# Two seven-product levels in the down product, scans in the gate groups, dt broadcast by DMA

### What is the reference?

```python
xn = _layernorm(x, axis=-1)
# branch 1
xp = jnp.einsum('btd,ed->bte', xn, W_in)
dt = jax.nn.softplus(jnp.einsum('btd,hd->bth', xp, W_dt) + b_dt)   # 32 heads
a = jnp.exp(dt[..., None] * -jnp.exp(log_A))                       # (b, t, 32, 64)
ys[t] = a[t] * ys[t - 1] + xp[t]                                   # the scan
y1 = jnp.einsum('btd,ed->bte', ys, W_out)
# branch 2
gate = jax.nn.silu((xn @ w_gate) * s_gate)
up = (xn @ w_up) * s_up
y2 = ((gate * up) @ w_down) * s_down
out = x + y1 + y2
```

### What was edited?

- Down takes two levels of seven products: 7 outer times 7 inner products of 4 tiles with 16 matmuls each. Its 49 F operands are made in the gate groups (inner sums after every second group, outer sums after every fourth) and stored in f16; four of the seven outer weight operands are made from int8 slices in the gate groups, one slice in each group, and stored to a scratch tensor; the other three are cast by the DMA. The inner weight sums stay in down.
- A gate group takes gate and up of 128 columns together in another seven-product form, with chained sums that accumulate in PSUM after a copy by ScalarE.
- The front writes x by W_in and dt to scratch tensors. 48 scans of 768 steps move into gate groups 2 to 49; the dt rows are broadcast to the lanes by a DMA, so the selector matmuls and the bf16 halves of dt are gone.
- In the front, the order of the loads, transposes and units differs, and ScalarE takes half of the transposed copies.
- W_out's weights are cast by the DMA on the way into SBUF, as before, each as soon as the operands that lie in its place are done.

The core of the diff:

```diff
+SEG_LEN = (256, 512, 512, 512, 512)
+NS = 48
+SG0 = 2
+SL = 768
+ORD_Q = (0, 1, 5, 6, 3, 4, 2)
+ORD_R = (0, 1, 5, 6, 4, 3, 2)
...
-    f_scr = nc.dram_tensor("f_scr", [7, 4, P, NPAIR, 256], BF16, kind="Internal").ap()
+    xp_scr = nc.dram_tensor("xp_scr", [NE, P, T], F32, kind="Internal").ap()
+    dt_scr = nc.dram_tensor("dt_scr", [32, T], F32, kind="Internal").ap()
+    f_scr = nc.dram_tensor("f_scr", [7, 7, 2, P, 16, 256], F16, kind="Internal").ap()
+    t_scr = nc.dram_tensor("t_scr", [4, 4, P, 16, QW], F16, kind="Internal").ap()
...
+    def pe_gate():
+        for g in range(NG):
+            A = 0 if g % 2 == 0 else 3
+            w = wr[g % 2]
+            prods = ((A, w[:, 0], X11, 1), (1, w[:, 1], X21, 1), (A, wop[:, 1], T2, 0),
+                     (A, wop[:, 0], T1, 0), (2, wop[:, 2], T3, 1), (A, wop[:, 3], X22, 0),
+                     (2, w[:, 3], T4, 0))
...
+                    elif k == 2 and h == 0:
+                        TE.wait_ge(s_ws, 4 * g + 2)
+                        TE.wait_ge(s_cp, 4 * g + 1)
+                        if g == 0:
+                            TE.wait_ge(s_xs, 4)
+                    elif k == 3:
+                        TE.wait_ge(s_cp, 4 * g + 2 + h)
+                    elif k == 4 and h == 0:
+                        TE.wait_ge(s_ws, 4 * g + 3)
+                        if g:
+                            TE.wait_ge(s_c, 3 * (g - 1) + 3)
+                        else:
+                            TE.wait_ge(s_xs, 8)
+                    elif k == 5 and h == 0:
+                        TE.wait_ge(s_ws, 4 * g + 4)
+                        TE.wait_ge(s_cp, 4 * g + 4)
+                    elif k == 6 and h == 0:
+                        TE.wait_ge(s_c, 3 * g + 2)
...
-    def pe_sel(ch, u):
...
-        TE.matmul(bank(6, ln), sel[64:128, et * P:(et + 1) * P], dthl[64:128, c0:c0 + ln],
-                  start=True, stop=True).then_inc(s_sel, 1)
...
+    def pe_front():
...
+        for u in range(NU):
+            pe_unit(u)
...
+                if at_u == u:
+                    pe_transpose(t)
+            if u >= 3:
+                pe_dt(u - 3)
...
+    def pe_down():
+        for qi in range(7):
+            b = w_slots(qi)
+            set_a, set_b = 4 * (qi % 2), 4 * (1 - qi % 2)
+            for k in range(7):
+                p = 7 * qi + k
+                base = set_b if k in (1, 3, 5) else set_a
...
+                    for kt in range(16):
+                        inst = TE.matmul(bank(base + t), F_b[hf % 4][:, kt, (t % 2) * P:(t % 2 + 1) * P],
+                                         W[:, kt, :], start=fresh and kt == 0, stop=(kt == 15),
+                                         skip_group_check=not fresh)
+                    inst.then_inc(s_d, 1)
...
+    def act_gate():
+        for g in range(NG):
+            A = 0 if g % 2 == 0 else 3
+            AC.wait_ge(s_m, 14 * g + 2)
+            if g:
+                AC.wait_ge(s_f, 2 * g)
+            AC.activation(out=sA[:, :], in_=pair(A), func=AF.Copy).then_inc(s_cp, 1)
+            for h in range(2):
+                AC.wait_ge(s_m, 14 * g + 5 + h)
+                AC.activation(out=sB[:, h * 512:(h + 1) * 512], in_=bank(2 * A + h),
+                              func=AF.Copy).then_inc(s_cp, 1)
+            AC.wait_ge(s_m, 14 * g + 8)
+            AC.activation(out=sD[:, :], in_=pair(A), func=AF.Copy).then_inc(s_cp, 1)
+            if g == 0:
+                act_softplus(4)
+            AC.wait_ge(s_c, 3 * g + 1)
+            AC.activation(out=sA[:, :], in_=sA[:, :], func=AF.Silu,
+                          scale=sg_c[:, g:g + 1]).then_inc(s_g, 1)
+            k = g - SG0
+            if 0 <= k < NS:
+                if k == 0:
+                    AC.wait_ge(s_nA, 1)
+                AC.wait_ge(s_asl, 32 * (k + 1))
+                AC.activation(out=a_s[:, :], in_=a_s[:, :], func=AF.Exp,
+                              scale=negA[:, k // 3:k // 3 + 1]).then_inc(s_a, 1)
+            AC.wait_ge(s_m, 14 * g + 12)
+            AC.activation(out=g2[:, :], in_=pair(A), func=AF.Silu,
+                          scale=sg_c[:, g:g + 1]).then_inc(s_g, 1)
...
+    def dve_ws12(g):
+        w = wr[g % 2]
+        VE.wait_ge(s_wr[g % 2], 16 * (g // 2 + 1))
+        if g:
+            VE.wait_ge(s_m, 14 * (g - 1) + 8)
+        VE.tensor_add(out=wop[:, 0], in0=w[:, 2], in1=w[:, 3]).then_inc(s_ws, 1)
+        VE.wait_ge(s_ws, 4 * g + 1)
+        VE.tensor_sub(out=wop[:, 1], in0=wop[:, 0], in1=w[:, 0]).then_inc(s_ws, 1)
...
+    def dve_inner(i):
+        fb = FB[i % 2]
+        VE.wait_ge(s_f, 4 * i + 4)
+        vchain(VE.tensor_add(out=fb[:, :, 4, :], in0=fb[:, :, 6, :], in1=fb[:, :, 3, :]))
+        VE.tensor_sub(out=fb[:, :, 6, :], in0=fb[:, :, 0, :], in1=fb[:, :, 6, :])
+        vchain(VE.tensor_sub(out=fb[:, :, 5, :], in0=fb[:, :, 4, :], in1=fb[:, :, 0, :]))
+        VE.tensor_sub(out=fb[:, :, 2, :], in0=fb[:, :, 1, :], in1=fb[:, :, 5, :]).then_inc(s_fin, 1)
+    def dve_outer123(n):
+        VE.wait_ge(s_fin, 2 * n + 2)
+        if n:
+            VE.wait_ge(s_so[0], 32 * n)
+            VE.wait_ge(s_so[1], 16 * n)
+        VE.tensor_add(out=SO[0][:, :, :], in0=FB[0][:, 1], in1=FB[1][:, 1]).then_inc(s_fo, 1)
+        VE.tensor_sub(out=FB[0][:, 1], in0=FB[0][:, 0], in1=FB[0][:, 1]).then_inc(s_fo, 1)
+        VE.wait_ge(s_fo, 4 * n + 1)
+        VE.tensor_sub(out=SO[1][:, :, :], in0=SO[0][:, :, :], in1=FB[0][:, 0]).then_inc(s_fo, 1)
+    def dve_outer4(n):
+        VE.wait_ge(s_so[0], 32 * n + 16)
+        VE.wait_ge(s_fo, 4 * n + 3)
+        VE.tensor_sub(out=SO[0][:, :, :], in0=FB[1][:, 0], in1=SO[1][:, :, :]).then_inc(s_fo, 1)
+    def dve_wd(c):
+        VE.wait_ge(s_wraw, 16 * (c + 1))
+        if c:
+            VE.wait_ge(s_wts, 16 * c)
+        vchain(VE.tensor_sub(out=wt[:, 0, :], in0=wraw[:, 1, :], in1=wraw[:, 0, :]))
+        VE.tensor_sub(out=wt[:, 2, :], in0=wraw[:, 3, :], in1=wraw[:, 1, :])
+        vchain(VE.tensor_sub(out=wt[:, 1, :], in0=wraw[:, 3, :], in1=wt[:, 0, :]))
+        VE.tensor_sub(out=wt[:, 3, :], in0=wraw[:, 2, :], in1=wt[:, 1, :]).then_inc(s_wt, 1)
+    def dve_scan(k):
+        VE.wait_ge(s_xsl, 16 * (k + 1))
+        VE.wait_ge(s_a, k + 1)
+        vchain(VE.tensor_tensor_scan(out=xs[:, :], data0=a_s[:, :], data1=xs[:, :],
+                                     initial=0.0 if k % 3 == 0 else state[:, 0:1],
+                                     op0=ALU.mult, op1=ALU.add))
+        vchain(VE.tensor_copy(out=state[:, :], in_=xs[:, SL - 1:SL]))
+        VE.engine_nop().then_inc(s_scan, 1)
+    def dve_gate():
+        for g in range(NG):
+            VE.wait_ge(s_m, 14 * g + 4)
+            VE.wait_ge(s_cp, 4 * g + 1)
+            VE.tensor_add(out=sA[:, :], in0=sA[:, :], in1=pair(1)).then_inc(s_c, 1)
+            k = g - SG0
+            if g == 0:
+                VE.wait_ge(s_xp, 80)
+                dve_xsum(T3, X22, X12, 1)
+            if g and g % 4 == 0:
+                dve_outer123(g // 4 - 1)
+            else:
+                dve_wd(g)
+            if g + 1 < NG:
+                dve_ws12(g + 1)
+            if g == 0:
+                dve_dt(4)
+            VE.wait_ge(s_m, 14 * g + 10)
+            VE.wait_ge(s_cp, 4 * g + 4)
+            VE.tensor_add(out=sD[:, :], in0=sD[:, :], in1=pair(2)).then_inc(s_c, 1)
+            if g + 1 < NG:
+                dve_ws3(g + 1)
+            if g and g % 4 == 0:
+                dve_outer4(g // 4 - 1)
+            if 0 <= k < NS:
+                dve_scan(k)
+            if g + 1 < NG:
+                dve_ws4(g + 1)
+            if g and g % 4 == 0:
+                dve_wd(g)
+            if g % 4 == 0 and g:
+                VE.wait_ge(s_f0, 32 * (g // 4))
+            if g % 4 == 2 and g > 2:
+                VE.wait_ge(s_f1, 32 * (g // 4))
+            if g == 0:
+                for i in range(6):
+                    VE.wait_ge(s_xst[i], 16 * len(range(i, NU, 6)))
+            VE.wait_ge(s_g, 2 * g + 2)
+            VE.wait_ge(s_c, 3 * g + 2)
+            VE.scalar_tensor_tensor(out=fb_out(g, 1), in0=two(sD), scalar=sup[:, g:g + 1],
+                                    in1=two(g2), op0=ALU.mult, op1=ALU.mult).then_inc(s_f, 1)
+            VE.wait_ge(s_m, 14 * g + 14)
+            VE.tensor_add(out=sB[:, :], in0=sB[:, :], in1=pair(2)).then_inc(s_c, 1)
+            VE.wait_ge(s_c, 3 * g + 3)
+            VE.scalar_tensor_tensor(out=fb_out(g, 0), in0=two(sB), scalar=sup[:, g:g + 1],
+                                    in1=two(sA), op0=ALU.mult, op1=ALU.mult).then_inc(s_f, 1)
+            if g % 2 == 1:
+                dve_inner(g // 2)
...
+    def sp_scan_loads(k):
+        et, c = k // 3, k % 3
+        if k == 0:
+            SY.wait_ge(s_dts, 16 * 5)
+            SY.wait_ge(s_m, 14)
+            for i in range(6):
+                SY.wait_ge(s_xst[i], 16 * len(range(i, NU, 6)))
+        else:
+            SY.wait_ge(s_scan, k)
+        for j in range(2):
+            h = 2 * et + j
```

(346 more changed lines are left out.)

1092 lines of the change are left out of this document (400 added, 692 removed).

### What did one profiled run look like?

One profiled execution on the slowest core, in us unless ns is written; L12 is line 12 of the kernel. 1 busy time (PEld: TensorE's weight loads), 2 busy tenths in 40 slices (PEclk: granted clock), 3 DMA queues, 4 the chain that ended last, 5 costly groups with the idle time before them and its releaser, 6 DMA issues.

```text
span 3032.1 us, 34749 instructions; the slowest of 8 cores (3018.9 to 3032.1 us)
## 1 busy us (share of the span) xinstructions
PE 2905.1 (96%) x13504; PEld 1306.5 (43%) x13504; DVE 1530.3 (50%) x1710; ACT 443.8 (15%) x528; POOL 88.8 (3%) x169
## 2 busy tenths in 40 slices
PE   4978988999999999999999999979999999999999
PEld 3523333444444444444444444434444444444444
DVE  3345566656565665656566565623211455514544
ACT  3333422121211112121111212100000000000000
POOL 1010001000000000000000000000000000000000
PEclk9988999999999999999999999999999999999999
DMA  9313214243343424334342433489977688976875
GB/s 208 91 25 81 49 21 101 67 90 82 75 92 79 91 66 91 79 78 91 80 91 66 90 77 80 90 193 239 266 241 256 238 279 266 290 265 238 284 252 172
DMA packets 201120, 425.33 MB, mean 140 GB/s; under 512 B 10432, under 2 KB 133440, under 8 KB 180608
## 3 DMA queue, kind: packets, MB, share of 16 engines
q1 hardware_dynamic: 175664, 313.92, 38.5%
q0 software_dynamic: 25296, 109.19, 13.3%
HBM read 297.38 MB, written 100.66 MB: 131 GB/s over the span
## 4 chain that ended last, share of the span: by engine, by line
PE 92%; DVE 4%; DMA 2%; issue 1%; ACT 1%; DVEq 0%; SPq 0%; ACTq 0%
PE ps L362 51%; PE ps L419 25%; PE ps L296 7%; PE ps L393 6%; DVE xp L598 2%; DMA xt<-x_full 1%; DMA xb<-x_full 1%; PE ps L261 1%; PE ps L240 1%; ACT ab L471 0%; PE ps L276 0%; ACT xn L437 0%; DVE stat L540 0%; DVE xpbf L571 0%; DVE B L714 0%
## 5 line engine op out<-in xcount | busy, mean ns | idle before, releaser
L419 PE MATMUL ps<-B,F 128*128 128x512 bf16 x3584 | 775.7, 380 | 5.9 <-DVE B L714 5.9
L362 PE MATMUL ps<-X,wop 128*128 128x512 f16 x3072 | 685.1, 379 | 1.1 <-ACT ab L471 1.1
L419 PEld LDWEIGHTS ps<-B,F 128*128 128x128 bf16 x3584 | 350.9, 98 | 430.5 <-issue 9.0
L362 PEld LDWEIGHTS ps<-X,wop 128*128 128x128 f16 x3072 | 300.0, 98 | 363.6 <-issue 3.0
L296 PE MATMUL ps<-X,win 128*128 128x512 f16 x1024 | 256.1, 399 | 0.0
L393 PE MATMUL ps<-wo,ysT 128*128 128x512 bf16 x1024 | 224.6, 383 | 19.5 <-DMA wo<-woT 14.5
L362 PE MATMUL ps<-SA,wop 128*128 128x512 f16 x1024 | 233.3, 381 | 4.8 <-DVE wop L620 4.8
L362 PE MATMUL ps<-X,wr 128*128 128x512 f16 x1024 | 232.0, 379 | 0.0
L362 PE MATMUL ps<-SD,wop 128*128 128x512 f16 x1024 | 232.0, 379 | 0.0
L362 PE MATMUL ps<-SC,wr 128*128 128x512 f16 x1024 | 231.5, 379 | 0.0
L648 DVE TENSOR_TENSOR s4b<-s4b,ps 128x1024 f32<-128x1024 f32 x64 | 78.2, 1221 | 263.0 <-PE ps L362 263.0
(11 more groups left out here) (92 smaller groups left out, 1776.6 us busy)
## 6 DMA issues: line engine op xcount, KB each, us to landing
F<-f_scr SPq DMA_DIRECT2D x56, 2048.0 KB, 9.9
wr<-wgu POOLq DMA_DIRECT2D x64, 1024.0 KB, 5.5
f_scr<-fop SPq DMA_DIRECT2D x32, 1792.0 KB, 13.8
raw<-wd SPq DMA_DIRECT2D x80, 512.0 KB, 10.5
xb<-x_full SPq DMA_DIRECT2D x18, 1024.0 KB, 6.2
xt<-x_full SPq DMA_DIRECT2D x64, 256.0 KB, 8.1
r_scr<-ot SPq DMA_DIRECT2D x64, 256.0 KB, 6.6
B<-wd POOLq DMA_DIRECT2D x16, 1024.0 KB, 14.1
```

Of the source, the lines that this page charges most:

```text
L362: inst = TE.matmul(bank(bk + h), lhs[:, kt, :], rhs[:, kt, h * 512:(h + 1) * 512], start=bool(first) and kt == 0, stop=(kt == 7), skip_gro ...
L419: inst = TE.matmul(bank(tp), Ft[:, kt, off:off + P], B_b[b % 2][kt // 16][:, kt % 16, :], start=(kt == 0 and st not in (1, 3, 5)), stop=(k ...
```

### How long did it take before?

| | |
|---|---|
| time, median of 3 runs | 3042.57 us (3033.92 to 3507.56) |
| the profiled execution's span, slowest of 8 cores | 3032.1 us (3018.9 to 3032.1) |
| TensorE busy | 2905.1 us, 96% |
| VectorE busy | 1530.3 us, 50% |
| ScalarE busy | 443.8 us, 15% |
| stages by the matmuls' lines: front, gate, W_out, down | to about 455, to about 2002, to about 2250, to the end |
| TensorE busy in 0 to 75, 75 to 150, 150 to 225, 225 to 300 us | 36.0, 75.0, 53.9, 59.0 us |
| TensorE busy in 300 to 375, 375 to 450, 450 to 525 us | 70.6, 67.5, 66.4 us |
| granted TensorE clock in 150 to 225 us and in 550 to 1950 us | 0.86 and 1.00 |
| DMA engines' busy share in the gate stage (1000 to 1500 us) and in down (2400 to 2700 us) | 0.38 at 83 GB/s and 0.81 at 263 GB/s |

### Faster or slower?

The kernel now needs 3.3% less time.

The changed kernel is faster: ratio 0.9667 of the time before, 95% interval 0.9636 to 0.9698. In microseconds that is 2932.85 and 2937.89 beside 3033.92 to 3042.57 before. Three of the five executions of the changed kernel ran with one die at a lower clock (3120.93 to 3241.38 us) and are left out of the ratio, as such executions of the kernel before are.

A forecast was written before the change was run, and what follows sets the result against it. TensorE was taken to bound the kernel nearly everywhere. From 3042 us, down -77, front -120 and gate groups +230 gave 3075 us, range 2925 to 3200; over 2% faster 0.28, within 2% 0.36, over 2% slower 0.36.

The forecast's parts named there:

- front -120: Before the gate groups: without scans and selector matmuls, matmuls back to back, it takes 335 us, 120 us less.
- down -77: In down: 3136 matmuls instead of 3584 save 97 us, of which later weight loads take back some 20.
- gate groups +230: In the gate groups: VectorE's late products cost fifteen times 15.5 us, about 230 us.
- the VectorE work of a gate group: In the gate groups: additions, products, weight, int8 and F sums and a scan fill some 93 us of 97 in four groups.
- a chain: In each fourth gate group: last products end some 12 us into the next group; TensorE waits about 6.5 us for ScalarE's copy.
- The second half of the same term: In the gate groups: six F stores, 40 us in one queue, delay the next w_down slice and the last product another 9 us.
- The prediction's own counter-case: In the gate groups: if the stores pass beside the slice, only the 6.5 us waits remain; time about 2940 us.

### Why was the prediction wrong?

The forecast was 3075 us, slower by 1%, from the time before and three terms: front -120, down -77, gate groups +230; W_out had none. The measured times, 2932.85 and 2937.89 us, lie in the range of 2925 to 3200, close to its lower end, but the direction was wrong: the kernel is faster by 3.3%, because the gate groups cost 40 us more and not 230.

- **The step that failed is the VectorE work of a gate group.** It was put at some 93 us of 97 in four groups, with "four int8 sums of 2048 (half of 4.42 each)". From this the forecast drew a chain: in each fourth group VectorE's last product is late, ScalarE's copy waits for it, and TensorE waits 6.5 us for the copy. The int8 tile is 128 partitions by four slices of 512, and each sum takes one slice: the trace has `wt<-wraw` over 128x512 at 0.69 us, so the four take 2.75 us and not 8.8. VectorE then waits for TensorE in each group (145.9 us before the first addition alone), and the standstill of 6.5 us in each fourth group shrinks to 14.9 us in the whole stage on a core that keeps its clock. With three sums of 1880 elements put in beside the true ones, about the assumed length in all, the kernel took 3045.27 us, TensorE waiting 119.3 us for ScalarE's copy in 15 places, some 8 us each: this part of the chain was right, and its size hung on the length of the sums.
- **The second half of the same term was wrong in any case.** The forecast put six stores of F sums, issued in a row, at 40 us, the load of the next raw int8 slice behind them, and for that the last product another 9 us late in each cycle of four groups. In the cycle looked at on core 4 the stores' packets had passed 22 us after the first issue (953.7 to 975.9 us), 3.7 us a store, and in all 15 cycles of this core after 21 to 28 us. A store lands 7.8 us after its issue (median of the first ones), so that stores in a row overlap, and half of 13.8 us for each was too much. Nor does the slice come behind all of them: its issue waits for VectorE's sums in the same buffer, and at 975.88 us it found the stores gone and landed 8.9 us later. In the cycle from 752.0 us on it was issued at 775.4 us with the last stores' packets passing until about 780, and landed 13.9 us later. The Trainium skill, "DMA: Bandwidth & Descriptors", section "Queues, rings and completion order", says that on each DMA engine descriptors are consumed in ring order; the later landing in that cycle fits this. VectorE waited 93.1 us for the slices in the stage, up to 10.8 at a time, but it had the time: TensorE waited 14.9 us for the copy and 6.9 for VectorE's second addition. With the long sums, too, there was one wait for the copy in each cycle and 7.5 us for that addition in all, and the gate groups took 1710 us, 163 more than before and not 230.
- **The front, forecast at -120 us, gave -105.** Selector matmuls, exponentials and scans were what kept TensorE waiting. With these alone left out of the kernel before, and nothing else of the change, TensorE was busy for 74.55 and 75.00 us of the two windows of 75 us in which it had been for 53.9 and 59.0, and the ratio was 0.9641 (0.9622 to 0.966): 109 us. That the front no longer holds them is the main cause of the measured outcome.
- **The scans are not free where they went.** Leaving them out of the changed kernel, with their exponentials and loads, brought it from 0.9667 to 0.9523, 44 us. So their move is worth 109 - 44 = 65 us of the 101, and all the rest of the change, compared without scans on either side (0.9641 to 0.9523), is worth 36 us. Without them the gate groups took 1556 us on the slowest core, 9 more than before, so that most of the 40 us is theirs. The prediction counted them as 1.9 us of VectorE in a group. It did not count ScalarE: in each of these groups the exponential comes between the gates' functions, and the trace shows two table loads of 1.28 us each for it, which are gone without the scans. Which part made TensorE wait was not tried.
- **Down was forecast at -77 us and gave -52.** The matmuls' busy time fell from 775.7 to 691.8 us, 84 in place of 97; the waits rose from 5.9 to 27.9 us, all for F loads; and the time behind the last matmul's issue rose from 5 to 15 us, with the output stores. -84 + 22 + 10 = -52. The F loads stood behind loads that wait for VectorE in the same queue: with those moved to another queue no wait for F was left, but TensorE waited 57.3 us for VectorE's weight sums in its place, and the lowest time was 2955.89 us, above the changed kernel's 2932.85.
- **W_out was left out of the sum, without a reason, and lost 21 us.** Its idle time rose from 19.5 to 32.6 us, 25 of it for VectorE's first tiles (L811); its busy time rose by 7 us. VectorE was waiting itself: 21.6 us for the store of an F sum whose buffer the last outer sum needs, between the first tiles, and then up to 18.3 us for loads of x, with the DMA engines' share at 1.00 and more. This is read from the trace and was not tried alone.
- **The prediction's own counter-case named 2940 us**, within 8 us of the times, but this is luck: it let the stores pass beside the slice and kept 15 waits of 6.5 us, some 98 us in the gate groups where 40 were measured, and front, down and W_out together came out 61 us worse than in its sum.

### What carries over to other kernels?

Before a sum is built on an instruction's price, read the length of one operand from the program, slice by slice, and hold the busy share that follows against the engine's slack: here one tile's shape, read as one row, turned a stage with a third of VectorE idle into a full one. Work that stands in the way of a starved stage is worth moving to a stage with slack, but price it there as well, on each engine that it uses and in the group where the most work meets (here 44 us of the 109 came back). A load that waits for another engine's output holds back every load behind it in its queue (here F, 27.9 us); before it is moved to a second queue, look for the wait that comes next (here VectorE's weight sums).

### What did the runs show that was not expected?

On cores 2 and 3 the granted clock fell to 0.81 for about 15 us in 13 of the 16 cycles of four groups, with TensorE running without a gap before and, in the cycle shown, a DMA share above 1 (core 2: busy TensorE with its matmuls, clock, DMA share, GB/s):

```profile
950.00:956.00 6.00, 6.00 (x29) 1.00 0.82 270
956.00:962.00 6.00, 6.00 (x29) 0.95 1.09 271
962.00:968.00 6.00, 6.00 (x24) 0.81 1.12 263
968.00:974.00 6.00, 6.00 (x24) 0.81 1.14 253
974.00:980.00 6.00, 6.00 (x28) 0.96 1.04 277
980.00:986.00 6.00, 6.00 (x30) 1.00 0.86 201
```

There TensorE shows almost no waits in the gate stage (2.8 us on core 2), perhaps because the slower matmuls give VectorE its time in the fourth group; on cores 4 and 5, with a clock near 1.00, it waits 21.8 and 25.8 us. Both kinds of core end the stage within a few us of each other (1936.9 and 1931.3 us for the last product's issue on cores 2 and 4). The run with the loads of down on the other queue had the same gate groups and no stretch at 0.81 there, and they took 1588 us on core 2 beside 1587, so the clock alone isn't what makes the stage longer. The Trainium skill, "TensorE: Matmul & The Clock Gate", section "Seeing it yourself", tells of a limit at 13/16 of the clock (0.81) that takes a whole die and is held while the load lasts; here the level is the same, but it holds for 15 us at a time and, but for one such stretch on each of cores 0 and 1, on two cores of the die, with all four running the same groups. Why these two was not tried.
